# Softmax shifts through a staging tile and two DMAs, key rows issued by GpSimd, weight offsets read one tile sooner

**Profiler page.** How to read it: one execution, slowest core, us unless ns; L and a number is a source line. 1 busy time by engine, 2 the same in 40 slices (tenths; PEclk the granted TensorE clock), 3 DMA queues, 4 the chain that set the end, 5 groups by cost and what they waited for, 6 DMA issues and landing times. The chain is left out here.

```text
span 1864.8 us, 40224 instructions
## 1 busy us (share of the span) xinstructions
PE 1639.4 (88%) x15695; PEld 648.0 (35%) x15695; DVE 1526.5 (82%) x1809; ACT 1415.9 (76%) x2789; POOL 312.7 (17%) x607
## 2 busy tenths in 40 slices
PE   6784879665598999999999999999999999999996
PEld 5453753254495222222222222222222222222223
DVE  4752435758845999999999999999999999999972
ACT  3012547424442799999999999999999999999995
POOL 3471007516210000000000000000000000002232
PEclk9897999757797899999999999999999999999997
DMA  8114112221131001101011010010100101101032
GB/s 252 50 52 132 35 53 52 66 63 57 44 55 38 2 4 21 17 8 20 7 19 21 4 21 10 15 21 3 22 14 11 21 4 21 20 5 32 16 61 58
DMA packets 75356, 66.45 MB, mean 36 GB/s; under 512 B 19520, under 2 KB 63552, under 8 KB 74912
## 3 DMA queue, kind: packets, MB, share of 16 engines
q1 hardware_dynamic: 69024, 51.30, 12.1%
q0 software_dynamic: 6144, 12.60, 2.4%
HBM read 25.31 MB, written 23.20 MB: 26 GB/s over the span
## 5 line engine op out<-in xcount | busy, mean ns | idle before, releaser
L1647 DVE TENSOR_REDUCE at_tops<-bank 128x1 f32<-128x1024 f32 x1024 | 1180.3, 1216 | 44.4 <-PE bank L1526 37.0
L1614 ACT ACTIVATE experts_then_probs<-bank 128x512 f32<-128x512 f32 x2048 | 1093.1, 600 | 37.4 <-PE bank L1546 22.3
L1526 PE MATMUL bank<-keys,queries 64*128 64x512 bf16 x2048 | 643.9, 388 | 12.4 <-POOL at_shift L1447 4.3
L1546 PE MATMUL bank<-queries,keys 64*128 64x512 bf16 x2048 | 630.4, 383 | 21.3 <-ACT experts_then_probs L1614 14.8
L1562 PE MATMUL bank<-experts_then_probs,values 128*32 128x256 f32 x8192 | 641.2, 390 | 0.0
L1562 PEld LDWEIGHTS bank<-experts_then_probs,values 128*32 128x32 f32 x8192 | 167.8, 108 | 367.2 <-ACT experts_then_probs L1614 294.1
L1546 PEld LDWEIGHTS bank<-queries,keys 64*128 64x128 bf16 x2048 | 129.0, 93 | 475.4 <-ACT experts_then_probs L1614 412.3
L1466 POOL CAST at_shift<-at_neg 128x8 bf16<-128x8 f32 x64 | 14.0, 218 | 1083.3 <-DVE at_neg L1640 1083.3
L1526 PEld LDWEIGHTS bank<-keys,queries 64*128 64x128 bf16 x2048 | 128.8, 94 | 50.9 <-DVE at_tops L1647 46.2
L646 DVE COPY ep_weights<-WB 128x642 f32 x72 | 35.8, 497 | 82.8 <-DVE ep_slots L657 47.8
L1606 ACT ACTIVATE queries<-bank 3x512 bf16<-3x512 bf16 x128 | 75.4, 589 | 31.7 <-PE bank L1536 28.7
(11 more groups left out here) (246 smaller groups left out, 1397.2 us busy)
## 6 DMA issues: line engine op xcount, KB each, us to landing
queries<-operand_parts SPq DMA_DIRECT2D x192, 32.0 KB
keys<-operand_parts SPq DMA_DIRECT2D x192, 32.0 KB
sorted_pairs<-zeros SPq DMA_DIRECT2D x16, 288.0 KB, 3.3
xnT<-at_sumsT SPq DMA_DIRECT2D x256, 8.0 KB
sums<-at_sumsT SPq DMA_DIRECT2D x256, 1.0 KB
ep_slots<-sorted_pairs SPq DMA_DIRECT2D x4, 768.0 KB, 7.8
made_of_pairs<-ep_slots SPq DMA_DIRECT2D x4, 768.0 KB, 3.7
sorted_tokens<-zeros SPq DMA_DIRECT2D x8, 312.0 KB, 3.4
```

The lines of the kernel that those rows point to most:

```text
L1526: mm = nc.tensor.matmul(bank[:, unit_bank(u) + a % WIDE, :], queries[pair % 2][rows, at:at + P], keys[pair % 2][rows, kb * CHUNK:(kb + 1) ...
L1546: nc.tensor.matmul(bank[:, bank_of("score", n, s), :], keys[pair % 2][rows, at:at + P], queries[pair % 2][rows, c * CHUNK:(c + 1) * CHUNK] ...
L1614: nc.scalar.activation(probs[:, s % PR, :], bank[:, bank_of("score", n, s), :], ACT.Exp).then_inc(p_ready, 1)
L1647: nc.vector.tensor_reduce(tops[:, m % 2, h * TPC + qt, kb // WIDE:kb // WIDE + 1], bank[:, at:at + WIDE, :].rearrange("p b n -> p (b n)"), ...
```

**Starting point.**

| | before |
|---|---|
| time, median of 3 runs | 1867.62 us (1866.33 to 1868.9) |
| profiled execution: its own time | 1866.96 us |
| profiled execution: span | 1864.8 us |
| mean granted TensorE clock | 0.938 |
| VectorE busy | 1526.5 us (82%) |
| ScalarE busy | 1415.9 us (76%) |
| TensorE matmuls busy | 1639.4 us (88%) |
| GpSimd busy | 312.7 us (17%) |
| row maxima, L1647 VectorE, 1024 instructions | 1180.3 us busy, 44.4 us idle before them |
| exponentials, L1614 ScalarE, 2048 instructions | 1093.1 us busy, 37.4 us idle before them |
| shift copies, L1606 ScalarE, 128 instructions | 75.4 us busy |
| weight copies, L646 VectorE, 72 instructions | 35.8 us busy, 82.8 us idle before them |

**Reference program.**

```python
# first block: two experts of eight for each token
h = jax.nn.relu(xs @ W1[e] + b1[e])
ye = h @ W2[e] + b2[e]
...
# second block: 16 heads of 8 columns, 2048 x 2048 scores for each head and batch
scores = jnp.einsum('bqhd,bkhd->bhqk', q, k)
attn = jax.nn.softmax(scores.astype(jnp.float32), axis=-1)
out = jnp.einsum('bhqk,bkhd->bqhd', attn, v).reshape(b, s, HIDDEN)
...
x = x + s * g
```

**Patch.** In the expert loop the register read of the next offset stands behind the copy of the tile before, ahead of the waits of the addition. In the attention, ScalarE copies the transposed shifts of all 128 partitions once into a staging tile `shiftT`, and SyncE places two blocks of three rows with two DMAs; scores wait for those. Maxima run 20 steps ahead of the scores and not 16, and shifts are taken at step 26 and not 28. From the third pair on, GpSimd issues the loads of the keys. The row sums of a chunk go with one DMA and not four, in another order of rows, which the tensor of inverses and its loads follow. The finish reuses an existing buffer for its products.

```diff
-            for j in range(R - 1):
-                fetch(j)
+            for j in range(R - 1):
+                fetch(j, weights_of(j))
+            ahead = weights_of(R - 1)
             for j in range(SLOT_TILES0):
                 if j + R - 1 < SLOT_TILES0:
                     if j:
                         dve.wait_ge(y_out, j)
-                    fetch(j + R - 1)
+                    fetch(j + R - 1, ahead)
+                if j + R < SLOT_TILES0:
+                    ahead = weights_of(j + R)
                 dve.wait_ge(y_ready, j + 1)
...
-        sp.dma_start(scale_rows[to:to + DK, b * SEQ:(b + 1) * SEQ], inverses_dram[pair, h].partition_broadcast(DK)).then_inc(k.scales_in[b], 16)
+        sp.dma_start(scale_rows[to:to + DK, b * SEQ:(b + 1) * SEQ].rearrange("e (c t) -> e c t", t=256), inverses_dram[pair, :, h, :].partition_broadcast(DK)).then_inc(k.scales_in[b], 16)
...
-    AHEAD = 16
+    AHEAD = 20
...
-    SHIFTS_AT, COPY_AT = 28, 4
+    SHIFTS_AT, COPY_AT = 26, 4
...
+            def place_shifts(m):
+                pair, c = divmod(m, QC)
+                sp.wait_ge(shift_in, m + 1)
+                for h in range(2):
+                    rows = slice(h * HEAD_ROWS + SHIFT, h * HEAD_ROWS + SHIFT + PARTS)
+                    sp.dma_start(queries[pair % 2][rows, c * CHUNK:(c + 1) * CHUNK], shiftT[rows, m % 2, :]).then_inc(shift_placed[m % 2], 16)
...
-                    rows = h * HEAD_ROWS + (2 * c + q) * 8
-                    sp.dma_start(k.sums[rows:rows + 8, pair % 2, :],
-                                 sumsT[32 * j + DK:32 * j + DK + 1, n % SR, :].rearrange("o (a i) -> o a i", a=8)).then_inc(sums_in[pair % 2], 16)
+                sp.dma_start(k.sums[32 * c:32 * c + 32, pair % 2, :],
+                             sumsT[DK:P:32, n % SR, :].rearrange("j (a i) -> j a i", a=8)).then_inc(sums_in[pair % 2], 16)
+
+            place_shifts(0)
             for n in range(NCHUNKS):
                 pair, c = divmod(n, QC)
+                if n + 1 < NCHUNKS:
+                    place_shifts(n + 1)
                 if c == 0 and 1 <= pair < NPAIRS - 1:
                     sp.wait_ge(p_used, n * S // G)
                     load_rows(k, sp, U, pair + 1, 0, q_loaded[(pair + 1) % 2])
-                    load_rows(k, sp, U, pair + 1, 1, k_loaded[(pair + 1) % 2])
                 place_sums(n)
...
                     load(pair + 1)
+                    if 1 <= pair < NPAIRS - 1:
+                        load_rows(k, pool, U, pair + 1, 1, later_keys[(pair + 1) % 2])
...
             def score(n, s):
                 if s == 0:
-                    pe.wait_ge(shift_in, 2 * (n + 1))
+                    pe.wait_ge(shift_placed[n % 2], placed_until(n))
...
             def take_shifts(m):
                 act.wait_ge(shiftT_ready, m + 1)
-                pair, c = divmod(m, QC)
-                for h in range(2):
-                    rows = slice(h * HEAD_ROWS + SHIFT, h * HEAD_ROWS + SHIFT + PARTS)
-                    nc.scalar.activation(queries[pair % 2][rows, c * CHUNK:(c + 1) * CHUNK],
-                                         bank[rows, bank_of("shifts", m), 0:HALF].bitcast(BF16), ACT.Copy).then_inc(shift_in, 1)
+                if m >= 2:
+                    act.wait_ge(shift_placed[m % 2], placed_until(m - 2))
+                nc.scalar.activation(shiftT[:, m % 2, :], bank[:, bank_of("shifts", m), 0:HALF].bitcast(BF16), ACT.Copy).then_inc(shift_in, 1)
```

More of the change, by code:

```diff
@@ L641, in _, with weights_of, fetch @@
             k.wait_late(dve)
-            def fetch(j):
-                at = dve.value_load(r0.weight_at[0:1, j:j + 1], min_val=0, max_val=(EXPERTS - 1) * STRIDE0)
+            def weights_of(j):
+                return dve.value_load(r0.weight_at[0:1, j:j + 1], min_val=0, max_val=(EXPERTS - 1) * STRIDE0)
+            def fetch(j, at):
                 nc.vector.tensor_copy(wt[:, j % R, :], WB[:, bass.ds(at, STRIDE0)]).then_inc(w_ready, 1)
             for j in range(R - 1):
-                fetch(j)
+                fetch(j, weights_of(j))
+            ahead = weights_of(R - 1)
             for j in range(SLOT_TILES0):
@@ L1322, in invert_sums @@
 def invert_sums(k, dve, pair):
-    dve.wait_ge(k.sums_in[pair % 2], 16 * 4 * (SEQ // CHUNK) * (pair // 2 + 1))
+    dve.wait_ge(k.sums_in[pair % 2], 16 * (SEQ // CHUNK) * (pair // 2 + 1))
     if pair >= 2:
@@ L1332, in store_inverses @@
     sp.wait_ge(k.inv_ready, pair + 1)
-    sp.dma_start(inverses_dram[pair].rearrange("h (a i) -> (h a) i", i=32), k.inverses[:, pair % 2, :]).then_inc(k.inv_stored[pair % 2], 16)
+    sp.dma_start(inverses_dram[pair].rearrange("c h (a i) -> (c h a) i", i=32), k.inverses[:, pair % 2, :]).then_inc(k.inv_stored[pair % 2], 16)
 def load_inverses(k, sp, inverses_dram, scale_rows, pair):
@@ L1382, in softmax_attention @@
         shift = sb("shift", [P, TPC, P], BF16)
+        shiftT = sb("shiftT", [P, 2, CHUNK], BF16)
         sumsT = sb("sumsT", [P, SR, HALF])
@@ L1387, in softmax_attention @@
                              "shiftT_ready", "shift_in", "s_ready", "p_ready", "p_used", "sums_out"))
+        shift_placed = [sem(f"shift_placed{par}") for par in range(2)]
         attn_in, sums_in, inv_ready = k.attn_in, k.sums_in, k.inv_ready
@@ L1390, in softmax_attention @@
         q_loaded, k_loaded = k.q_loaded, k.k_loaded
+        later_keys = [sem(f"later_keys{par}") for par in range(2)]
         block = ctx.enter_context(nc.Block())
@@ L1409, in softmax_attention @@
         bank_of = lambda kind, n, s=0: S_BANK + turn_of[kind, n, s] % R
+        placed_until = lambda m: 16 * 2 * (m // 2 + 1)
         @block.sync
         def _(sp):
+            def place_shifts(m):
[4 more added lines that the diff above has]
+                    sp.dma_start(queries[pair % 2][rows, c * CHUNK:(c + 1) * CHUNK], shiftT[rows, m % 2, :]).then_inc(shift_placed[m % 2], 16)
             def place_sums(n):
@@ L1439, in _ @@
                         sp.wait_ge(q_loaded[par], 16 * LOADS[0] * NPAIRS // 2)
-                        sp.wait_ge(k_loaded[par], 16 * LOADS[1] * NPAIRS // 2)
+                        sp.wait_ge(later_keys[par], 16 * LOADS[1] * (NPAIRS // 2 - 1))
                         sp.wait_ge(k.inv_stored[par], 16 * (NPAIRS // 2 - 1))
@@ L1512, in free_bank @@
                     else:
-                        pe.wait_ge(shift_in, 2 * (m + 1))
+                        pe.wait_ge(shift_in, m + 1)
             def maximum(m, a):
@@ L1518, in maximum @@
                 if a == 0 and c == 0:
-                    for i, loaded in enumerate((q_loaded, k_loaded)):
-                        pe.wait_ge(loaded[pair % 2], 16 * LOADS[i] * (pair // 2 + 1))
+                    pe.wait_ge(q_loaded[pair % 2], 16 * LOADS[0] * (pair // 2 + 1))
+                    if pair < 2:
+                        pe.wait_ge(k_loaded[pair], 16 * LOADS[1])
+                    else:
+                        pe.wait_ge(later_keys[pair % 2], 16 * LOADS[1] * (pair // 2))
                 u = m * UNITS + a // WIDE
@@ L1665, in finish @@
         sem = stage_semaphores(k, ctx, "fin_")
-        sb = lambda name, shape: ctx.enter_context(nc.sbuf_tensor(f"fin_{name}", shape, F32))
-        product = sb("product", [P, 4, CHUNK])
+        product = k.shared[:, 0:4 * CHUNK].rearrange("p (n t) -> p n t", n=4)
         g_ready, projected, gated, added = (sem(n) for n in ("g_ready", "projected", "gated", "added"))
@@ L1888, in build @@
         scale_rows = U[:, 0, 0:2, :].rearrange("p a t -> p (a t)").bitcast(F32)
-        inverses_dram = nc.dram_tensor("inverses_of_sums", (BATCH * PAIRS, 2, SEQ), F32).ap()
+        inverses_dram = nc.dram_tensor("inverses_of_sums", (BATCH * PAIRS, SEQ // 256, 2, 256), F32).ap()
         k.sums = sb(whole, "sums", [P, 2, 32])
```

**Effect.** Faster: a run takes 1.3% less time than it did.

The changed kernel takes 1842.71 us in the median of 4 runs (1838.76 to 1844.11) against 1866.97 us before (4 runs), a ratio of 0.987 with a 95% interval of 0.985 to 0.988. It is 24 us faster. The profiled execution after took 1838.76 us, with a span of 1835.8 us.

A forecast was written before the change was run, and what follows sets the result against it. VectorE was taken to pace the expert loop, and its almost saturated maxima the attention, waiting behind ScalarE's shift copies. 20 us from each, the rest zero or cancelling, made 40 us: 1828 us, between 1812 and 1846.

The forecast's parts named there:

- the loop's term: Expert loop: offset read ahead cuts period of 1.44 us to near 1.07; about 0.3 us in 69 tiles, 20 us.
- the attention's term: Attention: one shift copy for two shortens VectorE's wait; two thirds of 29 us counted, 20 us, since shifts need DMAs.
- The bound of 29 us: Attention: VectorE can gain no more than its wait for TensorE, 0.46 us in 64 chunks, 29 us.
- the shifts' landing: Attention: two DMA issues of 0.62 us and about 1.6 us landing, against six exponentials, about 3.3 us.
- the keys issued by GpSimd and the new layout of the inverses: Attention: GpSimd issuing the keys and the inverses' new layout were both put at zero.
- its way to a slower time: Attention: shift DMAs take twice as long, TensorE stalls 1 us in 64 chunks, offset read gives nothing: 1930 us; slower 0.04.
- The tail: End: three fewer issues save about 2 us; four more maxima ahead of scores lengthen ScalarE's tail by about as much.

**Why the time fell by 24 us, and not by the 40 us forecast.**

The measured time is faster by 24 us chiefly because of the offset that is read one tile sooner: alone it made the kernel 20.3 us faster (1846.62 us against 1866.9 us). The rest of the change gave about 4 us. From the first maximum to the last, the attention became 6.0 us shorter (1211.0 us against 1217.0 us); with the disturbing DMAs moved out of the way it became 31.6 us shorter, so late DMAs gave back some 26 us.

The forecast was 1828 us, made of 20 us from the loop and 20 us from the attention, between 1812 and 1846 us. The measured 1842.71 us lie inside because that range was wide and the loop's term was right; of the attention's term less than a third came.

- The expert loop. The forecast read from two back-to-back copies, 0.74 us apart, that the read of an offset runs under a copy, and estimated 20 us, about 0.3 us in 69 tiles, from a period of 1.44 us that falls to near 1.07 us for VectorE and to 1.15 us where TensorE binds. The loop became 19.7 us shorter. This step held, but for one detail: TensorE binds nearly everywhere and not in some tiles. Copies stand 1.15 us apart, and the addition waits for TensorE in 62 of 72 tiles.
- Who bound the attention. The forecast put VectorE's wait of 0.46 us in each chunk down to ScalarE's two shift copies. With maxima 20 steps ahead and the shifts taken at step 26, but both copies kept, the kernel took 1868.59 us and a chunk stayed at 19.02 us, so the longer lead is not what helps; with one copy of all partitions in the place of two, besides the lead, a chunk that no other load disturbs takes 18.37 us. That fits the forecast, though one copy was not run with the old lead, and one copy took 0.60 us as estimated. The bound of 29 us that the forecast drew from the wait was slightly low: with the disturbing DMAs moved away the maxima took 31.6 us less than before. The chunk fell by 0.66 us and not by 0.46 us, partly because the maxima's own busy time fell by 6.5 us.
- The size of the attention's gain. The forecast counted 20 us, with the shifts' landing priced at two issues of 0.62 us and about 1.6 us. In an undisturbed chunk that was right: the shifts were used 2.7 us after the first issue. The failed step is that it put the keys issued by GpSimd and the new layout of the inverses at zero, without a reason, and priced the landing as if nothing else were under way or ahead in SyncE's queue. The maxima gained 6 us only. What it gave as its way to a slower time, shifts that land late in each of 64 chunks, came true in 15 of them.
- Keys and query rows, about 16 us. In one chunk of four GpSimd's twelve loads of key rows are under way when the shifts are issued; these then need 4.3 us until they are used, and VectorE waits about 1.1 us. With the keys held until the shifts had landed, and the query rows still right behind the shifts, that chunk's shifts needed 2.7 us again: the keys were the cause. That edit alone still gained nothing (1842.78 us), because SyncE, slowed in its query rows, then issued the next shifts 1.5 us late. With keys behind the shifts and SyncE's query rows behind the row sums, and the loads of inverses spread over three chunks, VectorE's wait between 800 and 1700 us fell from 13.5 us in 12 chunks to 3.2 us in 3, and the time to 1815.21 us.
- Inverses, about 13 us. Near the end the shifts of one chunk stood in SyncE's queue behind 28 loads of inverses: 5.1 us until their issue and another 9.3 us until they were used. With the loads spread over three chunks the kernel took 1826.57 us, 16.1 us less. The forecast did not look at this queue: before the change the shifts had gone through no DMA queue. The new layout that it put at zero has a part in this that no run isolates: the 28 issues took 14.2 us, where they had taken 10.7 us before.
- The tail. Three issues fewer were forecast to save 2 us and the longer lead to cost as much. From the last start of an exponential to the end of the span it is 29.5 us against 32.1 us, and from the last maximum to the last exponential 27.2 us against 25.7 us: about what was said. With the longer lead as the only change the latter was 28.0 us, 2.3 us more than before, so the cost of the lead is shown; the saving by fewer issues was not run alone.

That issuing engines do not keep transfers apart is also in the Trainium skill, "DMA: Bandwidth & Descriptors", section "Issuing engines are not separate DMA queues": DMAs run on the same 16 engines and interleave, whoever issued them, and a second issuer saves only issue time. This trace agrees: beside GpSimd's keys SyncE's shifts were used 4.3 us after their issue and not 2.7 us, and with the keys held back it was 2.7 us again.

What stays open: no run has the keys back on SyncE, or the query rows behind the sums as the only edit, and the two parts of the delay by the inverses, 5.1 us in the queue and 9.3 us from issue to use, went with one edit. With keys, query rows and inverses all moved three waits of up to 1.6 us remain between 800 and 1700 us; the longest is of shifts that stood 2.2 us behind query rows in SyncE's queue. The runs of the change differ by 5.4 us, and only the fastest of them has a trace.

**What to carry to other kernels.**

When a small DMA is put on a path that an engine waits for in every round, look at all that stands ahead of it in its issuer's queue and at all that the DMA engines carry at that moment, in the rare rounds above all: here 15 rounds of 64 gave back most of the gain. Moving a bulk load to another issuer took it out of the queue here, but not away from the DMA engines (4.3 us to the use of the shifts and not 2.7 us); a fixed place in the round, behind the small transfer and ahead of the next one, cleared both in most rounds (VectorE's wait fell from 13.5 to 3.2 us). And look for a register read that stands between a wait and the work it feeds: here it left 0.75 us of idle time in each tile, and issued behind an earlier instruction, one tile sooner, it left none and gave 20 us.

**What was not expected of the hardware.**

The shift copies cost the same for 3 partitions as for 128: 3 by 512 took 0.59 us, 128 by 512 took 0.60 us. After the wait of 11.45 us TensorE came back at the lower of its two levels. The windows of the changed kernel show it: in each row the stretch, then busy time with number of instructions by engine, the granted clock, DMA share and GB/s.

```profile
1744.00:1752.00 8.00, 8.00 (x89) 1.99 (x85) 8.00 (x10) 7.85 (x16) 1.33 (x6) 1.00 0.46 63
1752.00:1760.00 8.00, 4.88 (x52) 1.31 (x51) 5.66 (x6) 5.12 (x10) 3.54 (x4) 0.99 0.64 92
1760.00:1768.00 8.00, 0.00 (x0) 0.00 (x0) 0.00 (x0) 0.00 (x0) 0.00 (x0) 0.50 0.48 113
1768.00:1776.00 8.00, 7.67 (x60) 1.74 (x60) 5.06 (x5) 5.29 (x11) 0.00 (x0) 0.65 0.02 5
```

TensorE ran nothing from 1756.9 us to 1768.33 us. From 1760 us the granted clock is 0.50, 1.2 of 2.4 GHz, and the first matmuls behind the wait last 0.61 us instead of 0.39 us. VectorE's two waits of 0.75 us that follow fall in that stretch, so one late DMA cost 13.3 us and not 11.8 us. With the inverses spread the clock stays at 1.00 there.
